# Transposing the count blocks of a graph layer once as float32 instead of splitting them into two fp16 parts

## The edit

The chunks are turned as they are, by one float32 transpose per block. The two fp16 tiles, the instructions that fill them and their semaphores go. What had waited for the fp16 rest now waits for the load itself (TensorE) or for the chunk's last transpose (SyncE, before it loads the same chunk of the next window). VectorE is left with the last step of the three units and the end of the window.

```diff
@@ block.sync, body(w, last): for m in range(CH) @@
-                            sp.wait_ge(rest_done, CH * w + m + 1)
+                            sp.wait_ge(turn_done, 2 * CH * (w + 1) + 2 * m + 2)
                             load(w + 1, m)
                         if m in (1, 3, 5):
                             mlp.load_next(sp, u + m // 2)
                         if m in (4, 6):
                             mlp.store(sp, u + m // 2 - 2)
                     mlp.store(sp, u + 2)
@@ block.scalar @@
-                def split(w, m):
-                    act.wait_ge(counts_in[m], 16 * (w + 1))
-                    act.wait_ge(turn_done, 2 * CH * w + 2 * m + 2)
-                    nc.scalar.activation(high[:, m], counts[:, m], ACT.Copy, scale=0.25).then_inc(high_done, 1)
...
                         copy(w, m, 0)
-                        if m + 2 < CH:
-                            split(w, m + 2)
-                        elif not last:
-                            split(w + 1, m + 2 - CH)
                         first_layer(u, 2 * m - 1)
                         copy(w, m, 1)
                         first_layer(u, 2 * m)
...
@@ block.vector @@
-                def split(w, m):
-                    dve.wait_ge(high_done, CH * w + m + 1)
-                    nc.vector.scalar_tensor_tensor(rest[:, m], counts[:, m], 0.25, high[:, m], ALU.mult, ALU.subtract).then_inc(rest_done, 1)
...
-                def body(w, last):
-                    u = unit + UB * w
-                    for m in range(CH):
-                        if m + 2 < CH:
-                            split(w, m + 2)
-                        elif not last:
-                            split(w + 1, m + 2 - CH)
-                        if m in (3, 5):
-                            mlp.vector(nc, dve, u + (m - 3) // 2)
-                    mlp.vector(nc, dve, u + 2)
-                    take(w)
...
+                with dve.Fori(0, NW) as w:
+                    for n in range(UB):
+                        mlp.vector(nc, dve, unit + UB * w + n)
                     take(w)
@@ block.tensor, turn(w, m, h) @@
                     if h == 0:
-                        pe.wait_ge(rest_done, CH * w + m + 1)
+                        pe.wait_ge(counts_in[m], 16 * (w + 1))
                     pe.wait_ge(copy_done, n + 1)
                     for b in groups[h]:
                         at = (b - groups[h][0]) * P
-                        nc.tensor.matmul(turn_ps[:, h, at:at + P], high[:, m, b * P:(b + 1) * P], fours, start=True, stop=False)
-                        ins = nc.tensor.matmul(turn_ps[:, h, at:at + P], rest[:, m, b * P:(b + 1) * P], fours, start=False, stop=True)
+                        ins = nc.tensor.transpose(turn_ps[:, h, at:at + P], counts[:, m, b * P:(b + 1) * P], ident)
                     ins.then_inc(turn_done, 1)
```

More of the change, by code:

```diff
@@ L909, in sync_body, with mean_sums @@
             self.load_next(sp, u + 1)
-def mean_sums(nc, shared, c_dram, x_ext, fours, acc, degree, x, beta, shifted, mlp, unit):
+def mean_sums(nc, shared, c_dram, x_ext, ident, acc, degree, x, beta, shifted, mlp, unit):
     CH = 7
@@ L924, in mean_sums @@
         counts = sb("counts", [P, CH, wide])
-        high = sb("high", [P, CH, wide], f16)
-        rest = sb("rest", [P, CH, wide], f16)
         turned = sb("turned", [P, 2, 4 * P])
@@ L931, in mean_sums @@
         counts_in = [sem(f"mean_counts_in{m}") for m in range(CH)]
-        high_done = sem("mean_high_done")
-        rest_done = sem("mean_rest_done")
         turn_done = sem("mean_turn_done")
@@ L993, in first_layer, with body @@
                         mlp.scalar(nc, act, u + MEAN_PAIR1[q], range(2, 4))
-                def body(w, last):
+                def body(w):
                     u = unit + UB * w
@@ L1007, in _ @@
                 act.sem_inc(copy_done, 2)
[L1008 to L1012, removed]
+                with act.Fori(0, NW) as w:
+                    body(w)
             @block.vector
             def _(dve):
-                def split(w, m):
-                    dve.wait_ge(high_done, CH * w + m + 1)
-                    nc.vector.scalar_tensor_tensor(rest[:, m], counts[:, m], 0.25, high[:, m], ALU.mult, ALU.subtract).then_inc(rest_done, 1)
                 def take(w):
@@ L1029, in take @@
                     nc.vector.tensor_copy(degree[:, bass.ds(w, 1)], share[:, 1:2])
-                def body(w, last):
-                    u = unit + UB * w
-                    for m in range(CH):
-                        if m + 2 < CH:
-                            split(w, m + 2)
-                        elif not last:
-                            split(w + 1, m + 2 - CH)
-                        if m in (3, 5):
-                            mlp.vector(nc, dve, u + (m - 3) // 2)
-                    mlp.vector(nc, dve, u + 2)
-                    take(w)
[L1043 to L1048, removed]
+                dve.sem_inc(sum_taken, 1)
+                with dve.Fori(0, NW) as w:
+                    for n in range(UB):
+                        mlp.vector(nc, dve, unit + UB * w + n)
+                    take(w)
             @block.tensor
@@ L1623, in _, with begin @@
                 norm_rows(nc, dve, own, norm, chunk(x, NB - 1), NB - 1).then_inc(rows_done, 1)
-def begin(nc, st, shared, a, mlp, at, x, wh, s_nodes, s2_rows, spans, lane_iota, own_lane, ident, fours, node_scale,
+def begin(nc, st, shared, a, mlp, at, x, wh, s_nodes, s2_rows, spans, lane_iota, own_lane, ident, node_scale,
           lo_dram, ends_dram, words_dram, s_dram):
@@ L1795, in _ @@
             nc.vector.tensor_scalar(ident[:], lane_iota[:], own_lane[:], None, ALU.is_equal).then_inc(ident_done, 1)
-            nc.vector.tensor_scalar(fours[:], lane_iota[:], own_lane[:], 4.0, ALU.is_equal, ALU.mult)
             nc.vector.tensor_copy(at.cols[:], cols_f[:])
@@ L1855, in gnn_kernel @@
         ident = sb(top, "ident", [P, P])
-        fours = sb(top, "fours", [P, P], f16)
         x = sb(top, "x", [P, NW, D])
@@ L1872, in gnn_kernel @@
         with ExitStack() as st:
-            begin(nc, st, shared, a, mlp, at, x, wh, s_nodes, s2_rows, node_span, lane_iota, own_lane, ident, fours, node_scale,
+            begin(nc, st, shared, a, mlp, at, x, wh, s_nodes, s2_rows, node_span, lane_iota, own_lane, ident, node_scale,
                   lo_dram, ends_dram, words_dram, s_dram)
@@ L1885, in gnn_kernel @@
         soft_end(nc, shared, a, acc, tmp, x, wh, stat, first, node_scale)
-        mean_sums(nc, shared, c_dram, wh, fours[:], acc, degree, x, first.gamma[:, 1, :], tmp, mlp, UB * (NK // VB))
+        mean_sums(nc, shared, c_dram, wh, ident[:], acc, degree, x, first.gamma[:, 1, :], tmp, mlp, UB * (NK // VB))
         with nc.cleanup_on_exit():
```

## What the kernel has to compute

```python
row, col = (edge_index[0], edge_index[1])
nbr_sum = segment_sum(x[row], col, num_segments=num_nodes)
deg = segment_sum(ones_like(col), col, num_segments=num_nodes)
deg = clip(deg, 1.0)
aggregated = nbr_sum / deg[:, None]
...
combined = concatenate([x, aggregated @ agg_W + agg_b], axis=-1)
out = relu(combined @ W + b)
```

## Where the time went without the edit

| | before |
|---|---|
| median of three runs | 9165.65 us (9164.03 to 9179.41) |
| the profiled execution, its own time | 9176.98 us |
| the profiled execution, its span | 9175.2 us |
| granted TensorE clock, mean of the span | 0.909 |

### Profiler output for the unedited kernel

How to read it: one execution, slowest core, us unless ns; L and a number is a source line. 1 busy time by engine, 2 the same in 40 slices (tenths; PEclk the granted TensorE clock), 3 DMA queues, 4 the chain that set the end, 5 groups by cost and what they waited for, 6 DMA issues and landing times. The chain is left out here.

```text
span 9175.2 us, 194391 instructions
## 1 busy us (share of the span) xinstructions
PE 7436.7 (81%) x51013; PEld 5698.7 (62%) x51014; DVE 6251.3 (68%) x12582; ACT 4895.1 (53%) x8827; POOL 3359.2 (37%) x3274
## 2 busy tenths in 40 slices
PE   5999999978869999999967777777777777777774
PEld 3555555567757777777756555555555655555554
DVE  7988999999963333333466666666666677777777
ACT  3656666588855555555544444444455544444443
POOL 0000000000000000000067777777746677777776
PEclk8999999999989999999978888888888888888887
DMA  3333333366633333333222222222225566666665
GB/s 115 129 129 127 130 130 131 129 215 223 224 119 121 120 120 120 121 122 122 77 67 54 55 54 54 54 55 54 54 63 165 172 195 194 194 195 195 195 195 157
DMA packets 629329, 1179.87 MB, mean 129 GB/s; under 512 B 215323, under 2 KB 289356, under 8 KB 609829
## 3 DMA queue, kind: packets, MB, share of 16 engines
q1 hardware_dynamic: 499978, 861.11, 29.1%
q0 software_dynamic: 129280, 317.93, 12.4%
HBM read 902.02 MB, written 276.57 MB: 128 GB/s over the span
## 5 line engine op out<-in xcount | busy, mean ns | idle before, releaser
L2252 POOL DMA_INDIRECT att_kv_rows<-kv_dram,att_stage x1616 | 1659.8, 1027 | 583.8 <-issue 446.3
L2029 POOL DMA_INDIRECT conv_rows<-y_dram,conv_stage x1616 | 1633.4, 1011 | 501.0 <-issue 480.2
L1018 DVE SCALAR_TENSOR_TENSOR mean_rest<-mean_counts,mean_high 128x896 f16<-128x896 f32 x343 | 375.6, 1095 | 1041.0 <-ACT mean_high L979 1041.0
L694 PE MATMUL conv_part<-conv_msgs,conv_hot 128*128 128x256 f32 x3232 | 953.1, 448 | 0.0
L865 ACT ACTIVATE late_hid<-att_mlp,late_b 128x512 f32<-128x512 f32 x440 | 278.6, 684 | 1113.2 <-PE att_mlp L845 1113.2
L694 PE MATMUL att_part<-att_msgs,att_hot 128*128 128x128 f32 x3232 | 538.8, 317 | 410.2 <-DVE att_msgs L2388 404.7
L2007 ACT ACTIVATE conv_hid<-conv_hid_ps 100x512 f32<-100x512 f32 x408 | 221.4, 594 | 1185.1 <-PE conv_hid_ps L2038 1185.1
L234 PE MATMUL count_ps<-count_cols,count_rows 128*128 128x392 bf16 x3920 | 747.9, 337 | 70.5 <-DVE count_cols L200 68.1
L694 PEld LDWEIGHTS conv_part<-conv_msgs,conv_hot 128*128 128x128 f32 x3232 | 716.5, 233 | 110.1
L694 PEld LDWEIGHTS att_part<-att_msgs,att_hot 128*128 128x128 f32 x3232 | 456.3, 218 | 473.3 <-DVE att_msgs L2388 410.5
L1072 PE MATMUL mean_sum_ps<-wh,mean_turned 128*128 128x129 f32 x4802 | 696.1, 284 | 51.8 <-ACT mean_turned L987 51.3
(11 more groups left out here) (280 smaller groups left out, 16566.3 us busy)
## 6 DMA issues: line engine op xcount, KB each, us to landing
c_dram<-count_counts SPq DMA_DIRECT2D x392, 392.0 KB, 2.3
mean_counts<-c_dram SPq DMA_DIRECT2D x343, 448.0 KB, 3.7
att_w_rows<-w_dram SPq DMA_DIRECT2D x404, 256.0 KB
soft_counts<-c_dram SPq DMA_DIRECT2D x98, 1024.0 KB, 4.9
w_dram<-mlp_w SPq DMA_DIRECT2D x294, 256.0 KB, 2.0
mlp_feats<-in_feats SPq DMA_DIRECT2D x295, 192.0 KB, 2.6
soft_counts<-c_dram SPq DMA_DIRECT2D x49, 1088.0 KB, 5.0
att_lanes<-lo_dram SPq DMA_DIRECT2D x404, 128.0 KB
```

The source lines that it names most:

```text
L694: ins = nc.tensor.matmul(part, c.hot[:, s, t, :], rows[:, t, :], start=half == 0 and t == 0, stop=half == 1 and t == T - 1)
L1018: nc.vector.scalar_tensor_tensor(rest[:, m], counts[:, m], 0.25, high[:, m], ALU.mult, ALU.subtract).then_inc(rest_done, 1)
L2029: pool.indirect_dma_start(rows[:, s, t, :], None, y_dram, bass.IndirectOffsetOnAxis(ap=stage[:, s, t:t + 1], axis=0)).then_inc(gathered[s] ...
L2252: pool.indirect_dma_start(kv_rows[:, s, t, :], None, kv_dram, bass.IndirectOffsetOnAxis(ap=stage[:, s, t:t + 1], axis=0)).then_inc(gathere ...
```

## Expected

TensorE, busy for 95% of the mean layer at full clock, was taken as the bound. 9165.65 us less 51 (windows) and 3 (start) plus 17 (late store) gave about 9129; predicted 9130, range 9095 to 9176 us, 8 times in 10.

## Timing with the edit

About level: a run takes 0.38% more time than it did.

| | before | after |
|---|---|---|
| median | 9164.03 us (9 runs, 9159.09 to 9179.41) | 9200.31 us (9 runs, 9187.89 to 9215.99) |
| the profiled execution, its own time | 9176.98 us | 9211.02 us |
| the profiled execution, its span | 9175.2 us | 9209.2 us |

The ratio is 1.0038, with a 95% interval of 1.0027 to 1.0048: the changed kernel is slower by 36 us, 0.4%. (The median of before differs a little from that of the three runs known earlier, because six more are in it.)

The account below looks back on a forecast made before the run.

Parts of the forecast that it names:

- TensorE's own work would not move: Mean layer: a float32 transpose costs about 0.11 us per block, as does a pair of fp16 products; no gain or loss.
- The gain: Mean-layer windows: shorter TensorE waits and a sooner activation, about 1.05 us times 49, or 51 us; shorter stage start 3 us.
- 0.45 had been counted: TensorE's wait for the edge network's last step, twice a window: about 0.45 us saved each, 0.9 us a window.
- The activation that came sooner: Start of a window: ScalarE's first activation comes about 0.15 us sooner.
- The wait for ScalarE's copy ahead of the sums: Window's end: TensorE's 1.06 us wait stays, since no split stands ahead of that copy.
- The loss: Window's end: later gate, store queued behind a 448 KB load, first sums held back about 0.35 us; 17 us in all.
- The estimate: Middle unit's store goes out about 3 us later; last unit's VectorE step starts at about 3500.5 in place of 3499.62.
- the sum: Whole kernel: 9165.65 - 51 - 3 + 17, about 9129 us, with TensorE taken at full clock.
- the strongest objection: Window's end: store lands after whole load, TensorE stalls 1.5 us, 73 us in all, near 9185 us; chance of slower 0.14.

## Afterwards

### Why the prediction was wrong

**The main cause.** The change made the kernel 36 us slower because it moved the moment at which the DMA queue may go on. The queue issues, in one fixed order, the next counts and the stores of the edge network. Its gate had been the fp16 rest, made well before a chunk was turned; now it is the chunk's last transpose. At the window's end a 256 KB store now goes out 2 us before it is needed and behind a 448 KB load, and takes 3.9 us to land in place of 2.1 (medians). VectorE must wait for it before the last edge step and so takes the window's sums late, and TensorE idles 2.4 us there in place of 1.06 us; after about half of these stalls its granted clock falls. With the gate alone moved, and the fp16 split kept, the kernel before took 9274.0 us in place of 9171.2. With the change kept and the store put ahead of the load, it took 9107.1 us, and with the stores ahead of the gate as well 9107.9 us.

Lengths of one window, in us, from the starts of the takes in each trace (the float32 kernel on the left is the one with the stores ahead of the gate; with the store between gate and load it is 36.71):

| | store ahead of the load, or early gate | late gate, store behind the load |
|---|---|---|
| fp16 split and products | 37.90 (before) | 39.94 |
| float32 transposes | 36.70 | 38.79 (after) |

Down a column the transposes save 1.20 or 1.15 us; across a row the late, queued store costs 2.04 or 2.09 us. The two effects add, so over 49 windows: -1.20 x 49 = -59 us, +2.09 x 49 = +102 us, together +43 us. The last take of the stage came 41 us later, and the medians differ by 36 us.

**Stall and clock, told apart.** The changed kernel's own windows are of two kinds. These are two neighbours, from take to take, in the form start and end, length, busy us of PE, PEld, DVE, ACT and POOL, then the granted clock, DMA share and GB/s:

```profile
3475.44:3513.40 37.96, 35.31 (x267) 29.11 (x267) 5.02 (x13) 17.09 (x29) 0.00 (x0) 1.00 0.40 121
3513.40:3553.28 39.88, 36.86 (x267) 30.09 (x267) 5.01 (x12) 17.48 (x29) 0.00 (x0) 0.95 0.39 115
```

Of the 48 windows 25 ran at a clock of 1.00 and took 37.80 to 38.15 us, with a median of 37.94. The other 23 ran at 0.92 to 0.96; apart from the stage's last one they took 39.32 to 40.84 us. A window with the stall and a steady clock is thus 1.24 us longer than the 36.70 us without the stall. The rest of the 2.09 us, 0.85 on average, comes with the clock. The stall alone (1.24 x 49 = 61 us) would have used up the gain (59 us) and left the time as it was; by this count the falls of the clock (0.85 x 49 = 42 us) are what made the changed kernel slower. With the fp16 split kept and the gate alone moved, 14 of 48 windows kept the clock at 1.00, with a median of 38.92 us: 1.00 us of stall, and 1.04 us with the clock.

**That TensorE's own work would not move: right.** A float32 transpose costs 0.11 us from start to start, as the pair of fp16 products had. With the transposes in place and the stores put ahead of the gate, the stage ran at a clock of 1.00. The Trainium skill ("TensorE: Matmul & The Clock Gate", Part 4: PE-mode transpose) says that work in transpose mode does not count as busy for the clock in the way of matmuls; here, mixed among matmuls, the transposes lowered nothing (granted clock 1.00 from 3000 to 4000 us), so this case shows no harm from it.

**The gain, foreseen at 1.05 us a window and 3 us at the start: right in kind, a little small.** It measured 1.20 a window, and the first turning began 2.2 us sooner after the stage's first load was issued (2655.54 to 2659.19 in place of 2656.36 to 2662.20). VectorE's split had stood ahead of the edge step in VectorE's order, which held TensorE up twice a window. Without it, TensorE went from one step's first-layer products to the next second-layer products in 3.64 us (3521.21 to 3524.85, in the trace with the stores first) in place of 4.01 us (3516.84 to 3520.85, before): 0.37 us, where 0.45 had been counted. The activation that came sooner gives 0.16, as foreseen. The other 0.30 had not been counted: the first and the second half of a unit's second-layer products stand 3.01 us apart in place of 3.07 once and 3.14 twice a window, which accounts for it. The wait for ScalarE's copy ahead of the sums, which was to stay at 1.06 us, stayed (1.12 us).

**The loss, foreseen at 0.35 us a window: the step that failed.** The whole chain was named: later gate, store behind the load, late edge step, late take. It was priced at 17 us and cost about 102, because the stall was sized at 0.35 us a window where it is 1.24, and because the clock after a stall was put at nothing, without a reason. Two things were off:

- The store's landing. The estimate had the store go out 3 us later than before, which is at about 3497.5 by the trace of before (3494.41 there), and the edge step start at 3500.5; that leaves some 3.0 us to land, where the median before was 2.1. In the changed kernel the store issued at 3507.95 released VectorE at 3511.95, 4.0 us later, and the median is 3.9. The edge step started at 3511.95, 1.9 us after its products were ready (3507.98 + 2.08 = 3510.06, where 2.08 us is the time from their begin to the edge step with the store put ahead of the load), not 0.9 us late. From the start of the last unit's second half of products (3507.98 after, 3502.15 with the stores first) to the next window's first sums (3513.74 and 3506.66) it is 5.76 us in place of 4.51: 1.25 us of stall, not 0.35, and the windows at a steady clock say the same (1.24). The Trainium skill ("DMA: Bandwidth & Descriptors", Queues, rings and completion order) says that on each DMA engine the descriptors of one queue are consumed in ring order. The traces fit that: 3.9 us behind the load, 2.0 us with the store ahead of it. The 4.51 us is seen in the kernel with the stores ahead of the gate:

```profile
3502.15 1.95 PE L854 MATMUL mean_mlp<-mlp_w,mlp_hid 128*128 128x128 f32 x16
...
3506.66 1.15 PE L1036 MATMUL mean_sum_ps<-wh,mean_turned 128*128 128x129 f32 x8 [1.12 <-ACT mean_turned L976]
```

- The clock, which the sum held at its full level. The other 0.85 us a window (2.09 - 1.24) comes with its falls, in 23 of 48 windows; the granted clock of the stage fits it: 0.97 to 0.98 means that 2 to 3% of a 38.8 us window, 0.8 to 1.2 us, is lost. It came with the stall and went with it, in both kinds of turning. Without this term the sum would have ended near no change, inside the stated range of 9095 to 9176 us; with it the kernel took 9200.3.

The side that was named as the strongest objection, a store that lands only after the whole load, fits what happened: the load went out at 3507.42 and loads take a median of 3.7 us, which ends at about 3511.1, and the store had landed at 3511.95. Its stall of 1.5 us a window (73 us in all, to end near 9185 us) was near the 1.24 measured; the clock was missing from it. It should have been the likeliest case: landings of 3.6 us for the load and 2.1 us for the store stood in the trace, the store was to be issued half a microsecond behind the load, and no row that the forecast rests on showed the two overlapping.

**What stays open.** Stall and clock are told apart by the windows of one trace and not by an experiment of their own: no kernel had the stall at a steady clock throughout. Why only some stalls are followed by a fall was not tried. Nor do the runs show whether the store waits for all of the load's bytes or for a part of them.

### What to carry to other kernels

When a change deletes a stage of a pipeline, list what waited on that stage's semaphore for another purpose; here the queue used it as its permit to go on, and the replacement came later and changed what queued behind what. Put transfers whose completion somebody waits for soon ahead of large prefetches that nobody needs for another 30 us (here the last chunk of the next window): swapping store and load turned a loss of 36 us into a gain of 64 us (9107.1 beside 9171.2). Where TensorE is the limit, price a new stall above its own length, because the clock may fall after it; here 1.24 us of stall cost 2.09 us a window.

### What the runs showed of the hardware that was not expected

- A stall of 2.4 us of an otherwise full TensorE was enough, in about half of the windows (23 of 48), for the granted clock to fall to its lower level afterwards, for most of 3.9 us in the window shown; stalls of 1.06 to 1.12 us once a window left it at 1.00 through the whole stage in three kernels. TensorE was fully busy while the clock was low. In the changed kernel the sums of 3513.74 still ran at full speed after a 2.37 us stall and the fall came 1.1 us later; in another window, after a stall of 2.27 us (sums at 3594.12), none is seen, their eight instructions taking 1.16 us and the next four 1.13. After one of 2.84 us (sums at 3553.62) the same instructions took 2.09 and 2.08 us:

```profile
3553.62 2.09 PE L1036 MATMUL mean_sum_ps<-wh,mean_turned 128*128 128x129 f32 x8 [2.84 <-DVE acc L1000]
...
3555.64 2.08 PE L845 MATMUL mean_mlp<-mlp_feats,mlp_w 64*128 64x512 f32 x4
```

- A 256 KB store half a microsecond behind a 448 KB load on the same queue took a median of 3.9 us to land, behind a 192 KB load 3.4 us (with the stores ahead of the gate), and 2.0 us ahead of the 448 KB load. The DMA engines were not full: 64% busy from 3507.95 to 3511.95 us, while the store was on its way, and 57% in the 4 us after the issue at 3503.72 with the store ahead of the load.
- A float32 transpose is one instruction at 0.11 us start to start, half of a float32 matmul with as many columns (two instructions; the 16 in the timelines take 1.95 us with the last one's tail of 0.27, so 0.22 us a product).
